# Small Vector chains of a fused transformer kernel: one operand of each pair moved to PSUM

## The edit

`moments` copies the odd half of the statistics to PSUM and computes two gaps, one in SBUF and one in PSUM, so that no instruction of the chain has two inputs in SBUF. Sums go to PSUM, results that later instructions use as scalars stay in SBUF. `rsqrt` puts its input and alternate temporaries in PSUM, and computes three of its values twice, once for each memory. The digit constants lie in PSUM (bank 3, once attention no longer needs it) instead of SBUF. The small buffers take columns behind `D + NT` of bank 7; the wait for `centre_done` moves ahead of the first `norms`, and the conversion of the digits moves from before the attention to just before the search.

```diff
+        def small(words):
+            small_to[0] += words
+            return bank[7][:, small_to[0] - words:small_to[0]]
+        odd_p = small(NT * 3).rearrange("p (t v) -> p t v", v=3)
+        total, var_p, gap_p, ra, rt_p, rg_p = small(NT), small(NT), small(NT), small(2 * NT), small(2 * NT), small(2 * NT)
+        digits_i = bank[3][:, 0:(DIGITS + 1) * RADIX].bitcast(I32).rearrange("p (i k) -> p i k", k=RADIX)
...
             def moments(eps, w):
-                even, odd = stat[:, w, 0:3], stat[:, w, 3:6]
-                counted(nc.vector.tensor_tensor(gap[:, w], even[:, :, 1], odd[:, :, 1], ALU.subtract))
-                counted(nc.vector.tensor_tensor(var[:, w], even[:, :, 2], odd[:, :, 2], ALU.add))
-                then(nc.vector.tensor_tensor(mean[:, w], even[:, :, 1], odd[:, :, 1], ALU.add))
-                counted(nc.vector.tensor_scalar(var[:, w], var[:, w], (1.0 + eps) / D, eps * EPS_LN, ALU.mult, ALU.add))
-                counted(nc.vector.scalar_tensor_tensor(gap[:, w], gap[:, w], (1.0 + eps) / 4, gap[:, w], ALU.mult, ALU.mult))
-                then(nc.vector.tensor_scalar(mean[:, w], mean[:, w], 0.5, None, ALU.mult))
-                then(nc.vector.tensor_tensor(ra[:, NT + w.start:NT + w.stop], var[:, w], gap[:, w], ALU.add))
+                even, odd = stat[:, w, 0:3], odd_p[:, w, :]
+                then(nc.vector.tensor_copy(odd, stat[:, w, 3:6]))
+                for to in (gap, gap_p):
+                    counted(nc.vector.tensor_tensor(to[:, w], even[:, :, 1], odd[:, :, 1], ALU.subtract))
+                counted(nc.vector.tensor_tensor(var_p[:, w], even[:, :, 2], odd[:, :, 2], ALU.add))
+                then(nc.vector.tensor_tensor(total[:, w], even[:, :, 1], odd[:, :, 1], ALU.add))
+                counted(nc.vector.tensor_scalar(var[:, w], var_p[:, w], (1.0 + eps) / D, eps * EPS_LN, ALU.mult, ALU.add))
+                counted(nc.vector.scalar_tensor_tensor(gap_p[:, w], gap[:, w], (1.0 + eps) / 4, gap_p[:, w], ALU.mult, ALU.mult))
+                then(nc.vector.tensor_scalar(mean[:, w], total[:, w], 0.5, None, ALU.mult))
+                then(nc.vector.tensor_tensor(ra[:, NT + w.start:NT + w.stop], var[:, w], gap_p[:, w], ALU.add))
...
             def rsqrt(w):
-                then(nc.vector.tensor_scalar(ri[:, w], ra[:, w].bitcast(I32), 1, None, ALU.logical_shift_right))
-                then(nc.vector.tensor_scalar(rr[:, w].bitcast(I32), ri[:, w], -1.0, float(0x5E942580), ALU.mult, ALU.add))
-                then(nc.vector.tensor_tensor(rt[:, w], rr[:, w], rr[:, w], ALU.mult))
-                then(nc.vector.scalar_tensor_tensor(rt[:, w], rt[:, w], c0, ra[:, w], ALU.mult, ALU.mult))
-                then(nc.vector.scalar_tensor_tensor(rt[:, w], rt[:, w], c1, rt[:, w], ALU.add, ALU.mult))
-                then(nc.vector.scalar_tensor_tensor(rr[:, w], rt[:, w], c2, rr[:, w], ALU.add, ALU.mult))
-                then(nc.vector.tensor_tensor(rt[:, w], rr[:, w], rr[:, w], ALU.mult))
-                then(nc.vector.scalar_tensor_tensor(rt[:, w], rt[:, w], -0.5, ra[:, w], ALU.mult, ALU.mult))
-                then(nc.vector.scalar_tensor_tensor(rr[:, w], rt[:, w], 1.5, rr[:, w], ALU.add, ALU.mult))
+                then(nc.vector.tensor_scalar(rt_p[:, w].bitcast(I32), ra[:, w].bitcast(I32), 1, None, ALU.logical_shift_right))
+                for to, last in ((rg_p, counted), (rg, then)):
+                    last(nc.vector.tensor_scalar(to[:, w].bitcast(I32), rt_p[:, w].bitcast(I32), -1.0, float(0x5E942580), ALU.mult, ALU.add))
+                then(nc.vector.tensor_tensor(rt[:, w], rg[:, w], rg_p[:, w], ALU.mult))
+                counted(nc.vector.scalar_tensor_tensor(rt_p[:, w], rt[:, w], c0, ra[:, w], ALU.mult, ALU.mult))
+                then(nc.vector.scalar_tensor_tensor(rr[:, w], rt[:, w], c0, ra[:, w], ALU.mult, ALU.mult))
+                then(nc.vector.scalar_tensor_tensor(rt_p[:, w], rr[:, w], c1, rt_p[:, w], ALU.add, ALU.mult))
+                counted(nc.vector.scalar_tensor_tensor(rg_p[:, w], rt_p[:, w], c2, rg[:, w], ALU.add, ALU.mult))
+                then(nc.vector.scalar_tensor_tensor(rr[:, w], rt_p[:, w], c2, rg[:, w], ALU.add, ALU.mult))
+                then(nc.vector.tensor_tensor(rt[:, w], rr[:, w], rg_p[:, w], ALU.mult))
+                then(nc.vector.scalar_tensor_tensor(rt_p[:, w], rt[:, w], -0.5, ra[:, w], ALU.mult, ALU.mult))
+                then(nc.vector.scalar_tensor_tensor(rr[:, w], rt_p[:, w], 1.5, rr[:, w], ALU.add, ALU.mult))
...
-                nc.vector.scalar_tensor_tensor(shift[:, tiles], mean[:, tiles], -1.0, rr[:, rows_of], ALU.mult, ALU.mult).then_inc(signal, 1)
+                nc.vector.scalar_tensor_tensor(shift[:, tiles], total[:, tiles], -0.5, rr[:, rows_of], ALU.mult, ALU.mult).then_inc(signal, 1)
...
             dve.wait_ge(stat1_ready, H8)
+            dve.wait_ge(centre_done, 1)
             norms(EPS_A, first, norm_a)
...
-            dve.wait_ge(centre_done, 1)
             dve.wait_ge(s_late, 16)
...
-            nc.vector.tensor_copy(digits_i[:, :, :], f32c("digits").rearrange("p (i k) -> p i k", k=RADIX))
...
-            counted(nc.vector.tensor_copy(cand[:, :].bitcast(I32), digits_i[:, 0, :]))
+            dve.wait_ge(v_ready, NT)
+            counted(nc.vector.tensor_copy(digits_i[:, :, :], f32c("digits").rearrange("p (i k) -> p i k", k=RADIX)))
+            counted(nc.vector.tensor_copy(cand[:, :].bitcast(I32), f32c("digits")[:, 0:RADIX]))
```

More of the change, by code:

```diff
@@ L147, in perceiver @@
         gap = sb("gap", [P, NT])
+        rg = sb("rg", [P, 2 * NT])
         power = sb("power", [P, NT])
-        ra = sb("ra", [P, 2 * NT])
-        ri = sb("ri", [P, 2 * NT], I32)
         rt = sb("rt", [P, 2 * NT])
@@ L193, in perceiver @@
         psum_e = sb("psum_e", [P, NT])
-        digits_i = sb("digits_i", [P, DIGITS + 1, RADIX], I32)
         cand = sb("cand", [P, RADIX])
@@ L242, in perceiver @@
         bank = [ps(f"bank{i}") for i in range(8)]
+        small_to = [D + NT]
+        def small(words):
[4 more added lines that the diff above has]
+        digits_i = bank[3][:, 0:(DIGITS + 1) * RADIX].bitcast(I32).rearrange("p (i k) -> p i k", k=RADIX)
         s_const = sem("s_const")
```

## The program it belongs to

```python
x = x + xattn(_layernorm(x), ctx, lens, ...)   # rmsnorm, projection, depooled context rows (rmsnorm as well)
x = x + attn(_layernorm(x), ...)               # rmsnorm, 16 heads of 16, softmax, output projection
x = x + ffn(_layernorm(x), ...)                # rmsnorm, router, top-k per expert, two layers

def _layernorm(x, axis=-1, eps=1e-05):
    m = jnp.mean(x, axis=axis, keepdims=True)
    v = jnp.var(x, axis=axis, keepdims=True)
    return (x - m) / jnp.sqrt(v + eps)

# in ffn: each of 8 experts takes the 256 tokens with its highest probabilities
probs = jax.nn.softmax(logits, axis=-1)
gates, idx = jax.lax.top_k(probs.T, cap)
```

## Baseline

| what | us |
|---|---|
| PE busy | 278.5 (72%) |
| DVE busy | 275.3 (71%) |
| POOL busy | 255.7 (66%) |
| ACT busy | 199.2 (51%) |
| chain that ended last, by engine | DVE 33%, PE 32%, ACT 12%, issue 12%, POOL 5% |
| `moments` + `rsqrt` at the start | 9.50 to 21.03 |
| `rsqrt` around 44 us | 44.24 to 47.69 |
| `norms`, first half | 66.66 to 72.47 |
| `norms`, second half | 81.78 to 88.93 |
| `norms`, all tiles | 206.49 to 209.46 |
| digit search | 213.30 to 243.29 |
| L1122 (reads the totals in PSUM), inside the search | mean 0.171, idle before 13 of them 2.5 in all |

### Profiler output for the unedited kernel

The page is one execution under the profiler, slowest core; times in us unless marked ns, Lnnn a source line. Parts: engine busy times, 40 slices in busy tenths (PEclk is TensorE's granted clock), DMA queues, the critical chain, the costliest instruction groups (busy, mean ns, idle before and its releaser), DMA issues.

```text
span 387.0 us, 8191 instructions
## 1 busy us (share of the span) xinstructions
PE 278.5 (72%) x2609; PEld 238.3 (62%) x2609; DVE 275.3 (71%) x651; ACT 199.2 (51%) x411; POOL 255.7 (66%) x213
## 2 busy tenths in 40 slices
PE   0054598666799999999864001379999999999891
PEld 0042366444677887777653000269999989999891
DVE  4999646898788888888835897854657675585540
ACT  0147636122778878787652200137567375674650
POOL 6936337766887888878303980132888988988753
PEclk9999779896999999999965555558999989999998
DMA  7970000080010100101015340012354727645222
GB/s 242 400 305 1 0 1 3 0 325 3 2 54 27 54 27 27 54 27 54 30 56 171 89 148 0 0 29 55 111 135 152 241 46 245 178 118 192 29 27 28
DMA packets 24645, 35.65 MB, mean 92 GB/s; under 512 B 2096, under 2 KB 19248, under 8 KB 24496
## 3 DMA queue, kind: packets, MB, share of 16 engines
q1 hardware_dynamic: 21552, 31.19, 23.0%
q0 software_dynamic: 3072, 4.20, 6.3%
HBM read 29.09 MB, written 6.29 MB: 91 GB/s over the span
## 4 chain that ended last, share of the span: by engine, by line
DVE 33%; PE 32%; ACT 12%; issue 12%; POOL 5%; DMA 2%; DVEq 1%; ACTq 1%; SPq 0%; POOLq 0%
PE bank L1513 11%; PE bank L1505 7%; ACT Ebd L714 7%; DVE CTX L1108 3%; PE bank L1460 3%; PE bank L1284 3%; DVE X L1030 3%; DVE X L1034 2%; PE bank L1292 2%; ACT XA L680 2%; ACT X L705 2%; DVE CTX L1234 2%; DMA X<-in_x 2%; DVE ahead L1118 2%; POOL out L606 1%
## 5 line engine op out<-in xcount | busy, mean ns | idle before, releaser
L714 ACT ACTIVATE Ebd<-X 32x512 f32<-32x512 f32 x64 | 40.2, 627 | 6.4 <-DVE X L1034 5.8
L576 POOL TENSOR_TENSOR W2l<-V,W2h 128x1024 fp32r<-128x1024 f32 x16 | 42.2, 2641 | 0.5 <-ACT W2h L778 0.5
L606 POOL DMA_INDIRECT out<-CTX,IDX x16 | 32.7, 2044 | 13.7 <-DVE CTX L1234 11.6
L1505 PE MATMUL bank<-XETf,CTX 128*128 128x256 f32 x128 | 39.6, 392 | 0.0
L1505 PE MATMUL bank<-rounded,W1h 128*128 128x256 f32 x128 | 38.7, 385 | 0.0
L1513 PE MATMUL bank<-W2h,rounded 128*128 128x256 f32 x128 | 37.7, 295 | 1.4 <-POOL W2l L576 1.1
L531 POOL TENSOR_TENSOR X<-X,cf 128x1024 f32<-128x1024 f32 x16 | 38.2, 2387 | 0.0
L1513 PE MATMUL bank<-W2h,HMl 128*128 128x256 f32 x128 | 36.7, 286 | 0.0
L1513 PE MATMUL bank<-W2l,rounded 128*128 128x256 f32 x128 | 36.7, 286 | 0.0
L1355 PE MATMUL bank<-rounded,XTh 128*128 128x512 f32 (+1 forms) x128 | 30.5, 362 | 4.9 <-issue 3.4
L1220 DVE TENSOR_TENSOR HMl<-bank,rounded 128x512 fp32r<-128x512 f32 x32 | 21.9, 690 | 16.4 <-ACT rounded L789 15.8
(11 more groups left out here) (193 smaller groups left out, 881.0 us busy)
## 6 DMA issues: line engine op xcount, KB each, us to landing
CTX<-in_w SPq DMA_DIRECT2D x16, 512.0 KB, 6.6
V<-in_w SPq DMA_DIRECT2D x8, 1024.0 KB, 5.6
CTX<-in_ctx SPq DMA_DIRECT2D x4, 1024.0 KB, 11.4
X<-in_x SPq DMA_DIRECT2D x4, 512.0 KB, 6.5
out<-X SPq DMA_DIRECT2D x16, 128.0 KB, 1.7
x<-X SPq DMA_DIRECT2D x16, 128.0 KB, 1.8
CTX<-in_b SPq DMA_DIRECT2D x1, 1024.0 KB, 7.8
V<-in_w_qkv SPq DMA_DIRECT2D x1, 768.0 KB, 13.0
```

The source lines that it names most:

```text
L576: nc.gpsimd.tensor_tensor(W2l[:, f, :], W2[:, j, f, :], W2h[:, f, :].bitcast(F32), ALU.subtract).then_inc(w2l_ready, 1)
L606: nc.gpsimd.indirect_dma_start(out[:, :], bass.IndirectOffsetOnAxis(ap=IDX[:, e, h:h + 1], axis=0), Y[:, j, h, :], None, compute_op=ALU.ad ...
L714: last = nc.scalar.activation(Ebd[own, :, b, :], ST[own, :, :], ACT.Copy)
L1505: last = nc.tensor.matmul(bank[f // 2][:, (f % 2) * CAP:(f % 2 + 1) * CAP], w[:, f * P:(f + 1) * P], x, start=k == 0, stop=k == len(passes ...
```

## Measured

The edit saved 4.0% of the run time.

The changed kernel took 372.77 us in the median (370.91 to 373.66, 4 runs) against 388.25 us (386.44 to 388.80, 4 runs) before: a ratio of 0.9603, with a 95% interval of 0.9553 to 0.9652. The profiled execution has a span of 370.9 us against 387.0 us.

A forecast was written before the change was run, and what follows sets the result against it. DVE's small serial chains, stretched by running GpSimd instructions, were taken as the bound: 4.5 + 0.9 + 2.4 + 3.2 + 4.0 - 0.5 = 14.5, less about 1 for slack, so 388.7 - 13.5 = 375.2 us, range 369.5 to 381 (8 in 10).

The forecast's parts named there:

- 8.2 us at the first chain: First `moments` and `rsqrt` at the start: 11.5 us becomes about 3.3 without waits for GpSimd, minus 8.2 us.
- 0.9 at the second `rsqrt`: Small DVE chain around 44 us: removing its stretched steps takes off 0.9 us.
- 2.4 and 3.7 at the two norms: Norms ahead of attention: first 5.8 to 3.4 us, minus 2.4; second 7.15 to 3.4 us, minus 3.7.
- 4.0 in the search: Digit search: an iteration takes 1.70 us unstalled and five took longer; removing the stretch takes off 4.0 us.
- The cost of the doubled values: Copy and doubled values add about 0.5 us per chain, and 0.5 us in the last norms.
- slow writes into PSUM: Rival: PSUM writes take much longer than 0.17 us or still stall, giving about 391 us; no separate chance stated.
- a step with PSUM on one side runs at about 0.2 us whatever GpSimd does: Small DVE chains: any step with PSUM on one side should take about 0.2 us, whatever GpSimd runs.
- What of the first 8.2 us lasts: Normalised tiles and patch maxima, still in SBUF, would wait under GpSimd's sixteen additions; 4.5 of 8.2 us is kept.
- 1 us for this in the attention pipeline: Attention pipeline: about 1 us of slack given back, taken off the summed gain.
- 3.2 us of the 3.7 at the second norms: Second norms: of the 3.7 us removed, 3.2 us is kept in the sum.
- the wait for `centre_done`, which the prediction called free: Moved wait: costs nothing, since the matmul behind it ends at about 66.5 us.

## Afterwards

### Why the prediction was right, and the step of it that was mis-sized

**The main cause.** The kernel gained 15.5 us (388.25 to 372.77) because small steps on DVE no longer wait for GpSimd. Before, steps of 8 to 24 columns with two inputs in SBUF, and copies and steps with constants from SBUF to SBUF, lasted until the GpSimd instruction that ran had ended; moved so that one input of each two, or one side of the others, lies in PSUM, they do not wait. Four places show it: the first chain went from 11.53 to 3.23 us, the two norms ahead of attention from 5.81 and 7.15 to 3.31 and 3.29, and the digit search from 30.40 to 26.38. With only the digits moved the kernel took 383.24 us against 386.77; with only the first chain put back into SBUF the changed kernel has a ratio of 0.9755 to the kernel before instead of 0.9603. With the operands of the first chain all left in SBUF and GpSimd merely held back, its steps behind the patch comparison fell from 0.65 to 0.17 us and the kernel took 383.18 against 386.77. So it takes both, the operands in SBUF and a running GpSimd instruction.

The Trainium skill, page "SBUF — State Buffer", section "Who interferes with whom", says that a DVE instruction with at most one SBUF input, outside the 2-port perf modes (modes that also take the pair of ports which DVE shares with GpSimd), does not contend with GpSimd, and that with two SBUF inputs it contends with a GpSimd instruction that reads SBUF; the one that issues second blocks until the first has finished. The traces agree on two inputs: of ten forms run under back-to-back GpSimd additions each ended either after 0.16 to 0.20 us or within 0.03 us of the end of an addition, and the three with two SBUF inputs all ended with one (0.64 to 0.74 us). The copy (0.65) and the step with constants from SBUF to SBUF (0.24) did so too with a single SBUF input. That fits what the Trainium skill says only if they ran in a 2-port mode, and no view of these runs shows the mode.

**The sizes of the chains: right.** The prediction expected 8.2 us at the first chain, 0.9 at the second `rsqrt`, 2.4 and 3.7 at the two norms and 4.0 in the search, against an unstretched chain read from the last norms, where GpSimd was quiet. The timelines show 8.30, 0.85, 2.50, 3.86 and 4.02. The cost of the doubled values was put at 0.5 us in the last norms and is 0.56. An instruction that writes PSUM takes the same 0.17 us as one that writes SBUF, so the way in which the change could have lost time, slow writes into PSUM, did not occur. One sentence was too wide: that a step with PSUM on one side runs at about 0.2 us whatever GpSimd does. With both inputs in SBUF and only the output in PSUM a step took 0.74 us under the additions. The change has no such step, so this cost nothing.

**What of the first 8.2 us lasts: mis-sized.** The prediction kept 4.5 us, so it took 3.7 for the normalised tiles and the patch maxima behind the chain, which stayed in SBUF and now run under GpSimd's additions. They do wait: a tile takes 0.70 us instead of 0.41, and the first patch maximum 1.66 instead of 1.24. But up to the last tile these waits cost 2.3 us, not 3.7 (19.30 us from the first tile instead of 16.97), because bn_stats and the sums with a PSUM input in between do not wait, and only a few steps of each round do. What then lasts is known less well, since eight products of TensorE behind the last tile took 3.58 us in the trace of the kernel before (granted clock 0.50) and 1.99 in that of a kernel with the same code there (1.00). By the end of these products 8.3 us of chain have become 6.3 us against the first and 5.3 against the second. With the first chain alone put back into SBUF the times give 5.9 us, with an interval of about 3.4 to 8.4, which holds the 4.5 as well. So the term was too small, by 0.8 to 1.8 us as the traces have it, and part of the lead of 6.39 us in the two traces is the luck of the clock.

**A gain that no term held: 1.64 us.** Behind the norms of the first half TensorE's granted clock stayed at 1.00, where before the change it had been 0.71 and 0.60 in the first 5 us. TensorE had waited 3.55 us for the norms and now waited 1.21, and the eight products of the context took 1.89 instead of 3.62 us. With those norms alone put back into SBUF, TensorE waited 2.69 us, the clock fell to 0.50 and 0.83, and the products took 3.40 us; this cost 1.4 us. The page "TensorE: Matmul & The Clock Gate" of the Trainium skill, section "Part 1: The HAM clock gate", tells of two levels, 1.2 and 2.4 GHz, set by how busy the array has been of late; a clock of 0.50 in one stretch and 1.00 in others agrees with that.

**What was given back.** The prediction took 1 us for this in the attention pipeline and kept 3.2 us of the 3.7 at the second norms, so 1.5 us in all. Attention gave back 1.51 us, all in its first two steps, so the two together were right. The first product with the shares of the softmax waited for a GpSimd product of 2.37 us and took 1.77 us instead of 1.07, and the second step took 7.77 us instead of 7.00. The stretch between the second `rsqrt` and the norms was 0.36 us longer, but it varies by as much among kernels with the same chains there. In it lies the wait for `centre_done`, which the prediction called free and which held DVE for 0.19 us, since the work before it now came earlier. The last stretch, from the search to the end, was 0.72 us longer in this pair of traces; in two other kernels with the changed norms ahead of it it was shorter than before (142.95 and 143.11 us against 143.30), so this is not shown to be an effect of the change.

**The sum.** The prediction took off 13.5 us; the medians moved by 15.5 and the spans of the two traces by 16.1. Of the 2.6 us between 13.5 and 16.1, 1.9 are the first chain, part of which is the chance clock of the kernel before, and 1.6 the clock behind the norms, which no term held; the 0.7 and 0.4 us lost in the last stretch and ahead of the norms stand against them, and the other terms are off by 0.2 us together.

### What to carry to other kernels

Look in the timeline for steps of a serial DVE chain that take several times 0.17 us and end with a GpSimd instruction; if they do, put one input of each two into PSUM, and for copies and steps with constants the input or the output. A copy and a few doubled values cost 0.5 us per chain, so this pays only where GpSimd runs beside the chain: in the last norms, with GpSimd quiet, it lost 0.56 us. A shorter chain on one engine is worth more than its own time where it keeps TensorE from waiting long enough to lose its clock: here 2.5 us less of chain brought another 1.6. Before a difference between two traces is read as an effect, look at the same stretch in a third kernel that has the same code there: here one such stretch differed by 1.0 us for no reason of the code.

### What the runs showed of the hardware that was not expected

- An output in PSUM does not free a step with two SBUF inputs: it took 0.74 and 0.70 us under the additions.
- A reciprocal of 8 columns from SBUF to SBUF took 0.20 us in both rounds under the same additions in which a copy of the same shape took 0.65.
- A wait of TensorE of 2.69 to 3.55 us in front of the eight products of the context was followed by a granted clock of 0.50 to 0.71 in the next 2.5 us (four kernels); after a wait of 1.21 us it stayed at 1.00 (three kernels).
- The same eight products at the end of the patch stage, with the same code ahead of them, took 3.58 us in one kernel and 1.99 in another. In the second the clock had been at 0.50 shortly before (35.0 to 37.5 us), where in the first it was at 1.00.
- The change itself made one step that waits: the conversion of the first digits from SBUF to SBUF took 0.64 us instead of 0.16. It cost nothing that can be read, since TensorE's transpose was waited for anyway (the step behind it began 1.09 us after the start of the division of the probabilities, 1.06 before).
